# The last attention chunk in two halves, the last row group in two token tiles, and identity turns between the last FFNs

### What is the reference?

```python
# x: (2, 1024, 256); 16 heads of width 16; styles s1, s2 from cond
x1 = layernorm(x * s1)
q, k = heads(x1 @ Wq.T * q_dc), heads(x1 @ Wk.T * k_dc)
v_flat = (x1 @ Wv.T) * v_dc * s2
attn = softmax(q @ k.T * scale)
cond = (attn @ heads(v_flat)) @ Ww.T * w_dc + (v_flat @ Wu.T) * u_dc
x_q = mxfp4_pseudo_quant(cond)          # blocks of 32 channels: maximum, power of two, fp4 round, scale back
out = x + x_q @ mxfp4_pseudo_quant(Wffn).T + bias
```

### Which lines change?

The normalisation of the last chunk runs in two pieces of 256 queries, each announced by `late_rows`. On TensorE, group 6 is now projected in full (skip, then attention, behind the first piece) before group 7. VectorE scales group 7 back in two tiles, each announced by itself; each tile has its own turn, copy, FFN, PSUM bank, addition and store. 22 turns of the identity stand behind the FFN of group 5, and 6 behind the FFN of group 6.

```diff
-WARM_UP = (28, 40, 12)
+WARM_UP = (28, 40, 12, 22, 6)
...
-    LATE_BANK = {5: SPARE, 6: PV_BANK, 7: 0}
+    LATE_BANK, LAST_BANK, TURN_BANK = {5: SPARE, 6: PV_BANK}, (0, 1), (4, 5, 3)
...
 # SyncE
-            for u in range(5, U):
+            for u in range(5, U - 1):
                 store_out(u)
+            u = U - 1
+            b, k = divmod(2 * u, KT)
+            for t in range(2):
+                sp.wait_ge(y_ready, 3 + t)
+                sp.dma_start(out[b].rearrange("(p k) h -> p k h", k=KT)[:, k + t, :], e_y[:, u % 2, t * H:(t + 1) * H]).then_inc(out_stored[u % 2], 16)
...
 # ScalarE
+            act.wait_ge(late_ffn, 1)
+            for t in range(2):
+                act.wait_ge(late_turned, 2 + t)
+                nc.scalar.activation(e_qT[:, AFTER[1] % 2, t * H:(t + 1) * H], ps[:, TURN_BANK[1 + t], 0:P].bitcast(BF16),
+                                     ACT.Copy).then_inc(late_copied, 1)
...
 # VectorE
-            def normalise(n):
+            def normalise(n, pieces):
...
+                for i in range(pieces):
+                    width = BANK // pieces
+                    cols = slice(i * width, (i + 1) * width)
+                    ins = nc.vector.transpose(pv_T[:, cols], ps[:, PV_BANK, cols])
...
+                    step(nc.vector.reciprocal(inverse, by_block[:, :, D]))
...
+                    for j in range(G):
...
+                    ins = nc.vector.transpose(attn_T[channels, r, qh * BANK + i * width:qh * BANK + (i + 1) * width], pv_scaled[channels, cols])
+                    if pieces == 1:
+                        ins.then_inc(chunk_done, 1)
+                    else:
+                        ins.then_inc(late_rows, 1)
...
-                    normalise(g // KT)
+                    normalise(g // KT, 2 if g == ALL - 1 else 1)
...
-            step(nc.vector.tensor_tensor(e_fp4[:, u % 2, :], e_val[:, u % E_BUFS, :], e_magic[:, u % E_BUFS, :], ALU.subtract))
             dve.wait_ge(turned[u % 2], 16 * (u // 2))
-            nc.vector.tensor_tensor(blocks(e_q[:, u % 2, :]), blocks(e_fp4[:, u % 2, :]), spread(block_pow2[:, u % 2, :]),
-                                    ALU.mult).then_inc(last_quantised, 1)
-            for i, u in enumerate(LATE_FFN + AFTER):
+            for t in range(2):
+                sl = slice(t * H, (t + 1) * H)
+                step(nc.vector.tensor_tensor(e_fp4[:, u % 2, sl], e_val[:, u % E_BUFS, sl], e_magic[:, u % E_BUFS, sl], ALU.subtract))
+                pow2 = block_pow2[:, u % 2, t * NB:(t + 1) * NB].unsqueeze(2).to_broadcast([P, NB, QUANT_BLOCK])
+                nc.vector.tensor_tensor(blocks(e_q[:, u % 2, sl]), blocks(e_fp4[:, u % 2, sl]), pow2, ALU.mult).then_inc(last_quantised, 1)
+            for i, n in enumerate(LATE_FFN + AFTER[:-1]):
                 dve.wait_ge(late_ffn, i + 1)
-                add_residual(u, ps[:, LATE_BANK[u], :]).then_inc(y_ready, 1)
+                add_residual(n, ps[:, LATE_BANK[n], :]).then_inc(y_ready, 1)
+            b, k = divmod(2 * u, KT)
+            dve.wait_ge(out_stored[u % 2], 16 * (u // 2))
+            for t in range(2):
+                dve.wait_ge(late_ffn, 3 + t)
+                nc.vector.tensor_tensor(e_y[:, u % 2, t * H:(t + 1) * H], ps[:, LAST_BANK[t], 0:H], x_res[:, b, k + t, :],
+                                        ALU.add).then_inc(y_ready, 1)
...
 # TensorE
             for i, u in enumerate(AFTER):
                 for t in range(2):
                     cond_rows(ps[:, 2 * i + t, 0:H], u, t, attention=False)
-            for i, u in enumerate(AFTER):
                 for t in range(2):
                     ins = cond_rows(ps[:, 2 * i + t, 0:H], u, t, skip=False)
                 ins.then_inc(late_cond, 1)
...
+            warm_up(ps[:, TURN_BANK[0], :], WARM_UP[3])
...
+            warm_up(ps[:, TURN_BANK[0], :], WARM_UP[4])
+
+            u = AFTER[1]
+            for t in range(2):
+                pe.wait_ge(last_quantised, t + 1)
+                turn_tile(ps[:, TURN_BANK[1 + t], :], u, t, 0).then_inc(late_turned, 1)
+            for t in range(2):
+                pe.wait_ge(late_copied, 2 + t)
+                ffn_tile(ps[:, LAST_BANK[t], 0:H], u, t).then_inc(late_ffn, 1)
```

More of the change, by code:

```diff
@@ L260, in adaln_ffn_program @@
         turned = [sem(f"turned{i}") for i in range(2)]
+        late_rows = sem("late_rows")
         late_cond = sem("late_cond")
@@ L458, in _ @@
             turn_rows(5)
-            for u in range(5, U):
+            for u in range(5, U - 1):
                 store_out(u)
+            u = U - 1
[3 more added lines that the diff above has]
+                sp.dma_start(out[b].rearrange("(p k) h -> p k h", k=KT)[:, k + t, :], e_y[:, u % 2, t * H:(t + 1) * H]).then_inc(out_stored[u % 2], 16)
             for i in range(2):
-                sp.wait_ge(out_stored[i], 16 * U // 2)
+                sp.wait_ge(out_stored[i], 16 * (U // 2 + i))
         @block.gpsimd
@@ L611, in _ @@
                                          ACT.Exp, scale=SCALE).then_inc(exp_done, 1)
-            for i, u in enumerate(AFTER):
[L614 to L619, removed]
+            act.wait_ge(late_turned, 1)
+            act.wait_ge(spare_full, spare["ffn", 4] + 1)
+            nc.scalar.activation(e_qT[:, AFTER[0] % 2, :], ps[:, TURN_BANK[0], 0:BANK // 2].bitcast(BF16), ACT.Copy).then_inc(late_copied, 1)
+            act.wait_ge(late_ffn, 1)
[3 more added lines that the diff above has]
+                                     ACT.Copy).then_inc(late_copied, 1)
         @block.vector
@@ L846, in begin_group @@
                     row_maxima(r, a)
-            def normalise(n):
+            def normalise(n, pieces):
                 r, a, qh, _ = place(n * KT)
+                channels = slice(a * G * D, (a + 1) * G * D)
                 dve.wait_ge(pv_done, (n + 1) * KT)
[L852 to L866, removed]
@@ new lines, in normalise @@
+                for i in range(pieces):
[3 more added lines that the diff above has]
+                    if pieces == 1:
+                        ins.then_inc(pv_read, 1)
+                        dve.wait_ge(pv_read, n + 1)
+                    else:
+                        step(ins)
+                    by_block = pv_T[:, cols].rearrange("p (n c) -> p n c", c=HEAD_W)
+                    scaled = pv_scaled[:, cols].rearrange("p (n c) -> p n c", c=HEAD_W)
+                    inverse = pv_inverse[:, i * width // HEAD_W:(i + 1) * width // HEAD_W]
+                    step(nc.vector.reciprocal(inverse, by_block[:, :, D]))
+                    if n > 0 and i == 0:
+                        dve.wait_ge(chunk_done, n)
+                    for j in range(G):
+                        rows = slice(j * HEAD_W, (j + 1) * HEAD_W)
+                        to = a * G * D + (j // 2) * HEAD_W
+                        ins = nc.vector.tensor_tensor(scaled[to:to + HEAD_W, :, (j % 2) * D:(j % 2 + 1) * D], by_block[rows, :, 0:D],
+                                                      inverse[rows, :].unsqueeze(2).to_broadcast([HEAD_W, width // HEAD_W, D]), ALU.mult)
+                    step(ins)
+                    ins = nc.vector.transpose(attn_T[channels, r, qh * BANK + i * width:qh * BANK + (i + 1) * width], pv_scaled[channels, cols])
+                    if pieces == 1:
+                        ins.then_inc(chunk_done, 1)
+                    else:
+                        ins.then_inc(late_rows, 1)
@@ L1086, in cond_rows @@
                 if attention:
-                    pe.wait_ge(chunk_done, chunks_for(u))
+                    if u in AFTER:
+                        pe.wait_ge(chunk_done, chunks_for(u) - 1)
+                        pe.wait_ge(late_rows, AFTER.index(u) + 1)
+                    else:
+                        pe.wait_ge(chunk_done, chunks_for(u))
                     for c in range(C):
@@ L1091, in cond_rows, with ffn_tile @@
                 return ins
+            def ffn_tile(o, u, t):
+                for i in range(3):
+                    for c in range(C):
+                        ins = nc.tensor.matmul(o, e_qT[:, u % 2, (t * C + c) * P:(t * C + c + 1) * P], ffn_w3[:, i, c, :],
+                                               start=(i == 0 and c == 0), stop=(i == 2 and c == C - 1))
+                return ins
             def ffn_rows(bank, u):
                 for t in range(2):
[L1096 to L1099, removed]
+                    ins = ffn_tile(bank[:, t * H:(t + 1) * H], u, t)
                 return ins
@@ L1289, in _, with turn_tile @@
                 pe.wait_ge(turned[u % 2], 16 * (u // 2 + 1))
[L1290 to L1301, removed]
+                for t in range(2):
+                    ins = ffn_tile(ps[:, LATE_BANK[u], t * H:(t + 1) * H], u, t)
+                ins.then_inc(late_ffn, 1)
+            warm_up(ps[:, TURN_BANK[0], :], WARM_UP[3])
+            def turn_tile(bank, u, t, at):
+                o = bank[:, 0:BANK // 2].bitcast(BF16)
+                for c in range(C):
+                    n = t * C + c
```

(19 more changed lines are left out.)

### What did one profiled run look like?

The page is one execution under the profiler, slowest core; times in us unless marked ns, Lnnn a source line. Parts: engine busy times, 40 slices in busy tenths (PEclk is TensorE's granted clock), DMA queues, the critical chain, the costliest instruction groups (busy, mean ns, idle before and its releaser), DMA issues.

```text
span 358.8 us, 5521 instructions
## 1 busy us (share of the span) xinstructions
PE 332.7 (93%) x2072; PEld 137.1 (38%) x2072; DVE 199.1 (55%) x501; ACT 261.6 (73%) x308; POOL 24.2 (7%) x35
## 2 busy tenths in 40 slices
PE   6968998999899999999898999999999999999944
PEld 6734533233233233343333333244434333433632
DVE  3944365688856273645824483818280943444593
ACT  6466769777979877888876868869697798868000
POOL 4000000000000000000010020002030200012020
PEclk9978999999999999999999999999999999999985
DMA  7800376001706700570045000450174000001002
GB/s 210 273 3 7 97 179 190 3 0 41 174 23 46 247 5 3 142 212 2 0 106 132 2 15 2 115 121 11 36 185 98 16 32 29 0 16 46 0 0 90
DMA packets 15829, 26.06 MB, mean 73 GB/s; under 512 B 7728, under 2 KB 9648, under 8 KB 15408
## 3 DMA queue, kind: packets, MB, share of 16 engines
q1 hardware_dynamic: 15792, 25.58, 28.0%
HBM read 6.96 MB, written 2.10 MB: 25 GB/s over the span
## 4 chain that ended last, share of the span: by engine, by line
PE 74%; DVE 18%; ACT 3%; issue 2%; DMA 1%; SPq 0%; DVEq 0%; ACTq 0%
PE ps L1266 30%; PE ps L1248 19%; PE ps L1039 8%; PE ps L1085 5%; PE ps L1067 4%; PE ps L1089 4%; DVE pv_scaled L862 4%; PE ps L1098 2%; DVE pv_T L852 2%; ACT probs L610 1%; DMA probs<-in_x_dram 1%; PE ps L1075 1%; DVE bn L657 1%; DVE attn_T L866 1%; DVE small L798 1%
## 5 line engine op out<-in xcount | busy, mean ns | idle before, releaser
L610 ACT ACTIVATE probs<-ps 128x1024 f32<-128x1024 f32 x256 | 239.3, 1045 | 58.4 <-PE ps L1248 56.9
L1266 PE MATMUL ps<-probs,v_cur 128*32 128x512 f32 x1024 | 136.1, 604 | 0.9 <-DVE pv_T L852 0.5
L1248 PE MATMUL ps<-q_stack,k_stack 64*128 64x512 f32 x512 | 94.9, 448 | 1.0 <-ACT q_stack L552 1.0
L1248 PEld LDWEIGHTS ps<-q_stack,k_stack 64*128 64x128 f32 x512 | 39.4, 184 | 108.5 <-ACT probs L610 84.7
L1266 PEld LDWEIGHTS ps<-probs,v_cur 128*32 128x32 f32 x1024 | 20.4, 108 | 49.0 <-issue 39.9
L1039 PE MATMUL ps<-xn_T,wqk_T 128*128 128x512 f32 x64 | 33.8, 660 | 4.6 <-ACT xn_T L536 4.4
L862 DVE TENSOR_TENSOR pv_scaled<-pv_T,pv_inverse 32x256 f32<-32x256 f32 x64 | 31.2, 488 | 1.2
L798 DVE TENSOR_REDUCE small<-ps 128x16 f32<-128x512 f32 x8 | 5.5, 685 | 41.4 <-PE ps L1089 41.4
L852 DVE STREAM_TRANSPOSE pv_T<-ps 128x512 f32<-128x512 f32 x16 | 11.4, 716 | 30.6 <-PE ps L1266 30.6
L905 DVE TENSOR_SCALAR parts<-ps,demod 128x512 fp32r<-128x512 f32 x12 | 8.9, 738 | 26.0 <-PE ps L1039 25.7
L1039 PEld LDWEIGHTS ps<-xn_T,wqk_T 128*128 128x128 f32 x64 | 12.0, 205 | 19.6 <-issue 19.0
(11 more groups left out here) (124 smaller groups left out, 228.9 us busy)
## 6 DMA issues: line engine op xcount, KB each, us to landing
q_stack<-parts SPq DMA_DIRECT2D x56, 128.0 KB, 2.6
k_stack<-parts SPq DMA_DIRECT2D x56, 128.0 KB, 3.0
x_res<-in_x_dram SPq DMA_DIRECT2D x3, 1024.0 KB, 4.9
out_dram<-late SPq DMA_DIRECT2D x8, 256.0 KB, 2.5
probs<-in_x_dram SPq DMA_DIRECT2D x2, 256.0 KB, 4.4
probs<-in_x_dram SPq DMA_DIRECT2D x1, 512.0 KB, 6.3
k_stack<-parts SPq DMA_DIRECT2D x8, 64.0 KB, 2.1
q_stack<-parts SPq DMA_DIRECT2D x8, 64.0 KB, 2.1
```

The lines of the kernel that those rows point to most:

```text
L610: nc.scalar.activation(probs[:, at:at + 2 * BANK], ps[:, bank:bank + 2, :].rearrange("p a n -> p (a n)"), ACT.Exp, scale=SCALE).then_inc(e ...
L1248: ins = nc.tensor.matmul(ps[:, 2 * (i % S_BUFS) + tile, :], k_stack[rows, a, h, kt * P:(kt + 1) * P], q_stack[rows, a, h, qh * BANK:(qh + ...
L1266: ins = nc.tensor.matmul(ps[j * HEAD_W:(j + 1) * HEAD_W, PV_BANK, :], v_cur[:, a, kt, j, :], probs[:, at:at + BANK], start=(kt == 0), stop ...
```

### How long did it take before?

| what | value |
|---|---|
| time, median of 3 runs (lowest to highest) | 360.23 us (359.74 to 361.51) |
| the profiled execution: time, span | 360.66 us, 358.8 us |
| TensorE busy | 332.7 us (93% of the span) |
| VectorE busy | 199.1 us (55%) |
| ScalarE busy | 261.6 us (73%) |
| granted TensorE clock, mean | 0.973 of full speed |

### What happened to the run time?

New time over old: 0.9936, so faster.

| | before | after |
|---|---|---|
| time, median of 15 runs (lowest to highest) | 360.23 us (359.16 to 364.08) | 358.08 us (356.79 to 359.09) |
| the profiled execution: time, span | 360.66 us, 358.8 us | 359.09 us, 357.4 us |
| mean granted TensorE clock | 0.973 | 0.990 |

The ratio is 0.9936, with a 95% interval of 0.9917 to 0.9956: the kernel became faster by 2.3 us (1.6 to 3.0). That lies inside the range of the prediction, on the faster side of its 358.6. The profiled execution of the changed kernel was the longest of its 15 (359.09 us against a median of 358.08), so the two spans, 1.4 us apart, tell less of the gain than the times do.

A forecast was written before the change was run, and what follows sets the result against it. One chain through VectorE sets the end, with group 7's addition then waiting for group 5's store; 1.35 us from that addition and 0.25 from the last store sum to 1.6, so 360.23 becomes 358.6 us, between 357.5 and 359.7.

The forecast's parts named there:

- The store as the limit: Group 7's addition shares a buffer with group 5's store, landing at 353.65 us; it ends near 354.5 against 355.85, gaining 1.35 us.
- The front: Last chunk's normalisation in halves of 2.35 us each; VectorE starts quantising at 338.65 instead of 339.44 us, a gain of 0.8.
- The scaling in four halves: Scaling group 7 back on VectorE gives about 0.25 us back; additions of 5 and 6 start 0.5 us sooner, near 350.4.
- The last store: The final output store carries half the bytes, an estimated 0.25 us less.
- The clock: Group 7's FFN through near 353.6 us at the slow 2.74 us, or near 352.3 if identity turns keep the clock up.
- The sum of the prediction: Whole kernel: 1.6 us gained, 360.23 becomes 358.6 us.

### Why was the prediction right in direction and size, and which steps were off?

The last stretch is what runs from the start of the last chunk's normalisation to the end of the span; "into the stretch" counts from that start.

**The main cause.** The kernel became 2.15 us faster by the medians (360.23 to 358.08). In the two profiles the last stretch fell from 24.95 to 23.30 us, by 1.65 us. Two things made it: VectorE's chain starts quantising group 6 sooner, by 0.77 us, and the last addition no longer waits for a late and slow FFN of group 7 (through 21.27 us into the stretch before, 18.34 after) but for the store of group 5, whose buffer it shares (landed at 19.83). With the normalisation put back in one piece, 0.76 of the 1.65 us was lost (24.06 us; timed at 359.11 us). With the identity turns alone in the kernel before, which quicken the matmuls of the last FFNs and leave VectorE's chain up to the additions of 5 and 6 as it was (17.10 us in both), the stretch shrank by 0.81 us (timed at 358.93 us). Together that is 1.57 of 1.65 us. These shares are read from one profile of each kernel; the times agree in sign, but their intervals overlap that of the full change. The second share is not the turns' own: with the turns taken out of the changed kernel its stretch took 23.21 us, no longer than with them. There the last group's two token tiles start its FFN 16.86 us into the stretch instead of 18.53, and even at the slow 2.74 us it would be through at 19.60, ahead of the store's landing (an estimate from these rows).

**The store as the limit.** The prediction said that the addition of group 7 would end up waiting for the store of group 5, issued at about 351.15 us and landing 2.5 us later. The trace of the changed kernel has it issued at 351.42 and landed at 353.93 after 2.51 us, while the FFN was through at 352.44. With a buffer of its own for group 7 the last addition ended 1.82 us sooner. So this reason was right. Of the 2.93 us by which that FFN was through sooner (from 21.27 to 18.34 us into the stretch) 1.49 us ended in the wait, about half and not most, as the prediction had put it; the 1.27 us of its quicker rate ended there whole. The Trainium skill, "DMA: Bandwidth & Descriptors", section "Anatomy of one DMA — SWDGE (gpsimd) path", says that the semaphore of a transfer fires only once its last byte is confirmed at the target, and that this is most of a fixed cost near 2 us; it describes another path of issuing. The traces agree in kind: the changed kernel's half stores needed 2.0 us to land, the whole ones 2.5, so halving the bytes took off only 0.5.

**The front.** The last chunk is normalised in two halves instead of whole. Predicted: two pieces at 2.35 us each, and quantising 0.8 us sooner. Measured: the pieces span 2.38 us each (334.10 to 336.48, 336.51 to 338.89), the gain is 0.77 us. The whole took 3.50 us, so the cut costs 1.3 us of VectorE and still pays, because that engine stood idle for 2.09 us at this place. With the normalisation whole again and all else kept, that wait was back at 2.09 us and quantising at 5.59 us into the stretch, so projecting group 6 ahead of group 7 gives nothing there by itself; whether the halves need that order no run shows.

**The scaling in four halves.** VectorE scales group 7 back in four operations on 128x256 instead of two on 128x512. Predicted: 0.25 us given back. Measured: the additions start 0.49 us sooner where the front alone gave 0.77, and 0.27 us later than in a kernel with the same front and a whole last group.

**The last store.** It carries half the bytes. Predicted: 0.25 us less. Measured: from the last addition to the end 2.69 us instead of 2.95.

**The clock.** The prediction left two cases for group 7's FFN, slow (through near 353.6 us) or fast with the help of the turns (near 352.3). It was fast, 1.47 us instead of 2.74. What missed is the tie to the turns of the identity: with the 22 and the 6 new ones taken out the FFN of group 7 took 1.47 us too, since the granted clock had risen from 0.50 (1.2 GHz) to 1.00 (2.4 GHz) by 350 us; that kernel took 358.49 us. It cost the forecast nothing, as the store is waited for in either case: the prediction's own sum did not hang on it.

**What stays open.** The sum of the prediction, 1.6 us, is that of the profiles, 1.65. The timed gain is 2.3 us by the ratio, with an interval from 1.6 to 3.0, so the profiles lie at its near edge. In the kernel with the turns alone the profile shows 0.81 us and the times 1.0 to 2.1. One profile is a rough measure of a whole execution: the kernels' last stretch began anywhere from 332.53 to 334.10 us in their profiled executions, and the granted clock between 24 and 32 us, where the kernels do the same, was 0.84 in the earliest of them and 0.66 in the latest. So over a microsecond varies ahead of the stretch, where the change doesn't act, and that the forecast of 358.6 us came within 0.5 us of the median is finer than one profile can promise. What the rest of the timed gain is, no run here settled. The forecast put a gain of over 0.5% at 0.44 and a change within 0.5% at 0.50; the ratio is a gain of 0.64% (0.44 to 0.83%), so the less likely of the two came, by little.

Nor can the times tell whether the tiles of the last group are worth anything beside the turns: without them, with everything else in place, the kernel took 358.46 us and the stretch 23.35 us against 23.30. The split normalisation with neither tiles nor turns was not run.

### What carries over to other kernels?

When a tail is shortened, look for the buffer that its last step reuses and work out when the transfer that frees it will land: here the store's 2.51 us became the limit as soon as the matmuls ahead of it were quicker. A third buffer took the wait away, but in the trace 0.7 of the 1.8 us came back in stores that then moved at the same time, and the times (356.95 us, ratio 0.9913 against 0.9936) don't show the rest clear of noise. So a limit that is removed should be priced together with the one behind it. Cutting work in pieces pays on an engine that stands idle there (the normalisation, 1.3 us dearer and 0.77 us to the good) and costs on one that is busy through (the scaling, 0.27 us).

### What did the runs show of the hardware that was not expected?

TensorE's clock came back without filler work (matmuls whose result nobody uses, here the turns of the identity). In the changed kernel without the turns it fell to 0.50 between 346 and 347 us, behind an idle stretch of 2.6 us and a turn of 0.40; then came the 2.74 us of group 6's FFN, gaps of 0.25 and 0.47 us around a turn of 0.32, and the clock was at 1.00 from 350 us. In the kernel before, the idle stretch was 4.0 us long, the gaps behind the same FFN were 0.57 and 0.69 us around a turn of 0.61, and the clock stayed at 0.50 to the end. The Trainium skill, "TensorE: Matmul & The Clock Gate", section "What's actually happening", says that the gate follows how busy TensorE has recently been and passes either half or all of the pulses. The traces agree with both: stretches without a switch read 0.50 or 1.00, and the rise in the kernel whose gaps were shorter; which of the gaps decided it no run here shows. In the kernel before with the turns, the clock fell again in the middle of the last FFN (0.80 in the half microsecond from 352.0, 0.50 in the next), which took 1.80 us. With the split normalisation and the turns, TensorE stood idle for the same 1.38 and 0.69 us, ahead of group 7's turn and ahead of that FFN, and it took 1.48 us at 1.00 throughout, so these two gaps alone don't decide it.

In the changed kernel's view of DMA above, the half stores, in pieces of 1 KB per partition, moved 234 to 278 GB/s in the slices that they filled, and the whole stores, in pieces of 2 KB, 357 to 380 GB/s.
